# A cross-attention and quantised FFN kernel: FFN weights prepared in the background of the attention tiles, transposed by DMA

**Profile.** One profiled execution on the slowest core, in us unless ns is written; L12 is line 12 of the kernel. 1 busy time (PEld: TensorE's weight loads), 2 busy tenths in 40 slices (PEclk: granted clock), 3 DMA queues, 4 the chain that ended last, 5 costly groups with the idle time before them and its releaser, 6 DMA issues.

```text
span 692.3 us, 10589 instructions
## 1 busy us (share of the span) xinstructions
PE 626.8 (91%) x3392; PEld 411.1 (59%) x3416; DVE 544.8 (79%) x1035; ACT 422.0 (61%) x1154; POOL 178.1 (26%) x135
## 2 busy tenths in 40 slices
PE   5567699999999999999999795999999999799996
PEld 3356676877868778687786654444444444334442
DVE  2968657798787987879786677688889888776996
ACT  3744874957759577595775841554655654399700
POOL 4753433415435153441633500000000000001000
PEclk9969899999999999999999997799999999989999
DMA  8942330031311213110014011211111013349758
GB/s 286 392 169 64 119 123 1 30 97 58 123 62 47 84 53 121 61 61 31 30 62 183 2 62 62 74 62 61 62 62 58 2 54 144 138 167 289 134 109 182
DMA packets 16657, 68.89 MB, mean 100 GB/s; under 512 B 1755, under 2 KB 2267, under 8 KB 11240
## 3 DMA queue, kind: packets, MB, share of 16 engines
q1 hardware_dynamic: 15432, 60.78, 23.9%
q0 software_dynamic: 1184, 7.61, 5.8%
HBM read 45.83 MB, written 22.55 MB: 99 GB/s over the span
## 4 chain that ended last, share of the span: by engine, by line
PE 73%; DVE 11%; ACT 6%; DMA 5%; issue 2%; SPq 1%; DVEq 0%; POOL 0%
PE ps L1373 19%; PE ps L1151 18%; PE ps L1233 12%; PE ps L1210 8%; PE ps L1408 7%; PE ps L1224 5%; ACT pr L550 3%; DMA gu_stage<-w_gate 2%; DMA out<-x1in 2%; PE ps L1167 2%; PE ps L1398 1%; DVE kbd L751 1%; DVE wamax L718 1%; PE ps L1323 1%; DVE oT L829 1%
## 5 line engine op out<-in xcount | busy, mean ns | idle before, releaser
L1373 PE MATMUL ps<-xqT,wguT 128*128 128x512 bf16 x687 | 155.7, 383 | 2.2 <-DVE xqT L1014 1.0
L550 ACT ACTIVATE pr<-ps,nmx 128x77 f32<-128x77 f32 x512 | 136.4, 371 | 15.2 <-DVE nmx L805 12.5
L1373 PEld LDWEIGHTS ps<-xqT,wguT 128*128 128x128 bf16 x704 | 68.1, 99 | 86.4 <-DVE hs L1040 4.0
L672 ACT ACTIVATE sg<-ps,sgu_x 128x512 f32<-128x512 f32 x88 | 60.5, 687 | 77.8 <-PE ps L1373 75.3
L1233 PE MATMUL ps<-wo,oT 128*128 128x512 f32 x384 | 98.8, 404 | 5.4 <-DVE oT L829 5.2
L444 POOL TENSOR_TENSOR pr<-pr,inv 128x616 f32<-128x616 f32 x64 | 77.8, 1217 | 78.7 <-DVE inv L816 78.7
L1151 PE MATMUL ps<-xT,wq 128*128 128x512 f32 x384 | 97.1, 402 | 0.5 <-DVE xT L790 0.5
L1233 PEld LDWEIGHTS ps<-wo,oT 128*128 128x128 f32 x384 | 70.5, 191 | 22.5 <-DVE oT L829 8.1
L1151 PEld LDWEIGHTS ps<-xT,wq 128*128 128x128 f32 x384 | 71.3, 192 | 14.6 <-DVE xT L790 0.8
L1151 PE MATMUL ps<-kbd,qT 128*128 128x308 f32 x384 | 67.0, 323 | 6.2 <-ACT pr L550 4.4
L1408 PE MATMUL ps<-wdT,wguT 128*128 128x512 bf16 x302 | 68.9, 388 | 4.0 <-DVE wguT L1079 3.7
(11 more groups left out here) (132 smaller groups left out, 860.1 us busy)
## 6 DMA issues: line engine op xcount, KB each, us to landing
xin<-x SPq DMA_DIRECT2D x8, 1024.0 KB, 6.5
res<-x SPq DMA_DIRECT2D x8, 1024.0 KB, 4.8
out<-res SPq DMA_DIRECT2D x8, 1024.0 KB, 4.2
x1in<-out SPq DMA_DIRECT2D x8, 1024.0 KB, 4.8
out<-x1in POOLq DMA_DIRECT2D x7, 1024.0 KB, 8.0
h_dram<-hst SPq DMA_DIRECT2D x22, 256.0 KB, 2.0
hs<-h_dram SPq DMA_DIRECT2D x2, 2816.0 KB, 11.3
pr<-w_down SPq DMA_DIRECT2D x3, 704.0 KB, 13.3
```

Of the source, the lines that this page charges most:

```text
L550: m = act.activation(pr[:, k, h * KEYS:(h + 1) * KEYS], src, ACT.Exp, bias=nmx[:, k, h:h + 1], scale=-1.0, **sums)
L672: done(act.activation(sg[:, n % 2, :], ps[:, 2 * GU_BANK[n], :], ACT.Silu, scale=sgu_x[:, it:it + 1]), "silu")
L1373: m = pe.matmul(ps[:, 2 * GU_BANK[n] + part, :], wguT[:, k, part * I + it * P:part * I + (it + 1) * P], xqT[:, par, k, :], start=(k == 0), ...
```

**Starting point.**

| | us |
|---|---|
| median of 3 runs (lowest, highest) | 695.75 (693.4, 695.92) |
| the profiled execution, and its span | 693.98, 692.3 |
| busy in the span: TensorE, VectorE, ScalarE, GpSimd | 626.8, 544.8, 422.0, 178.1 |
| mean granted TensorE clock, share of full speed | 0.962 |
| preparation: start to the first block of scores reduced | 76.5 |
| DMA traffic, mean of 0 to 17 us and of 17 to 35 us | 284 GB/s, 393 GB/s |
| one attention tile in the middle of the stage | 43 |

**Task.**

```python
# x: (2, 2048, 512), ctx: (2, 77, 512), 16 heads of 32; w_gate, w_up: (1408, 512); w_down: (512, 1408)
def fq_w(w):                       # one scale for each row of w
    s = max(abs(w), axis=1) / 127
    return clip(round(w / s), -128, 127) * s
def fq_a(a, clip_factor):          # one scale for the whole tensor
    s = sigmoid(clip_factor) * max(abs(a)) / 127
    return clip(round(a / s), -128, 127) * s

q = layernorm(x) @ Wq.T + bq;  k = ctx @ Wk.T + bk;  v = ctx @ Wv.T + bv     # split into heads
x = x + softmax(q @ k.T / sqrt(32)) @ v @ Wo.T + bo
xq = fq_a(layernorm(x), clip_x)
h = fq_a(silu(xq @ fq_w(w_gate).T) * (xq @ fq_w(w_up).T), clip_down)
out = x + h @ fq_w(w_down).T
```

**Patch.** At first only x, the context, the attention's weights and biases are loaded. w_gate and w_up come as one input and are handled in 11 jobs of 256 rows, w_down in 4 jobs of 128 rows, two jobs to an attention tile, each in one of two halves of a new buffer `stage`: load, row maxima and scales (VectorE, at the end of the tile), scale and round (GpSimd, at its end of the tile), conversion to bf16 (ScalarE, in the first half of the next tile, behind the exponentials of k = 2 and k = 3), a DMA transpose out of and into SBUF, and then the next load into that half. The last two w_down jobs are finished in the gate stage. TensorE and ScalarE no longer transpose and copy weights.

`kbd`, the block diagonal K, is half as wide (154 columns instead of 308): each product of scores over 128 rows and 308 columns becomes two over 64 rows and 154 columns, into neighbouring PSUM banks. The K and V projections use other banks, and V of the second batch is projected within the first tile. GpSimd's tile loop is unrolled.

```diff
+HK = GK // 2
-        kbd = sb(s1, "kbd", [P, B, 2, KT, GK], F32R)
+        kbd = sb(s1, "kbd", [P, B, 2, KT, HK], F32R)
+        stage = sb(s1, "stage", [P, 2, I], F32)
...
@@ block.sync @@
+            def load_w(t, u):
+                if is_pair(t, u):
+                    sp.dma_start(stage[:, u, 0:2 * C].rearrange("p (m c) -> p m c", m=2),
+                                 pick(wgu_v, number(sp, t * 2 + u - 1))).then_inc(sem(f"ld_w{u}"), 16)
+                else:
+                    r = down_rows(t, u)
+                    sp.dma_start(stage[:, u, :], w_down[r * P:(r + 1) * P, :]).then_inc(sem(f"ld_w{u}"), 16)
+            def turn_w(t, u):
+                sp.wait_ge(sem("w_bf"), job_number(t, u))
+                w = stage[:, u, :].bitcast(BF16)
+                if is_pair(t, u):
+                    for m in range(2):
...
+                        sp.dma_start_transpose(dst, w[:, m * C:(m + 1) * C]).then_inc(sem(f"turned{u}"), 16)
+                else:
+                    r = down_rows(t, u)
+                    sp.dma_start_transpose(wdT[:, :, r * P:(r + 1) * P], w[:, 0:I]).then_inc(sem(f"turned{u}"), 16)
...
                     if not (first and par == 0):
+                        for u in range(2):
+                            if not (first and u == 0):
+                                turn_w(t - 1, u)
                         store_x1(behind, t - 1, 1 - par)
+                        for u in range(2):
+                            if not (first and u == 0):
+                                pairs_turned(t - 1, u)
+                            load_w(t, u)
@@ block.gpsimd, end of a tile @@
                 if not last:
                     ln1(t + 2)
+                if not (last and par):
+                    for u in range(2):
+                        if not (first and par == 0 and u == 0):
+                            w_round(t, u)
@@ block.scalar, tile @@
                     exps(t, k, 1)
+                    if k >= 2 and not first and not (begin and k == 2):
+                        w_whole(t - 1, k - 2)
@@ block.vector @@
+            def w_max(t, u):
...
+                landed(dve, f"ld_w{u}", t + u)
+                job = job_number(t, u)
+                done(dve.tensor_reduce(wmax[:, u, 0:n], w, AX.X, ALU.max, apply_absolute_value=True), "w_max")
+                dve.wait_ge(sem("w_max"), job)
+                done(dve.reciprocal(wrcp[:, u, 0:n], wmax[:, u, 0:n]), "w_rcp")
+                dve.wait_ge(sem("w_rcp"), job)
+                done(dve.tensor_scalar(winv[:, u, 0:n], wrcp[:, u, 0:n], QMAX, None, ALU.mult), "w_inv")
...
@@ block.vector, end of a tile @@
+                if not last:
+                    for u in range(2):
+                        if not (first and par == 0 and u == 0):
+                            w_max(t, u)
@@ block.vector, gate stage @@
+                        if first and par == 0 and it in (6, 8):
+                            w_max(TILES - 1, it // 8)
@@ block.tensor, scores @@
                 for g in (2 * hf, 2 * hf + 1):
-                    m = products(ps[:, s_bank(k, hf) + g % 2, 0:GK], 1,
-                                 lambda a, _: qT[:, a, g, k * P:(k + 1) * P], lambda b, _: kbd[:, par, b, g, :])
+                    for s, (a, b) in enumerate(((0, 0), (1, 0), (0, 1))):
+                        for r in range(2):
+                            rows = slice(P // 2 * r, P // 2 * (r + 1))
+                            m = pe.matmul(ps[:, s_bank(k, hf) + r, g % 2 * HK:(g % 2 + 1) * HK],
+                                          qT[rows, a, g, k * P:(k + 1) * P], kbd[rows, par, b, g, :],
+                                          start=(s == 0), stop=(s == 2))
@@ block.tensor, ahead of the first tile @@
             for k in range(KT):
                 x_T(0, 0, k)
-            for j in range(IT, IT + 4):
-                w_T(j)
-
+            pe.wait_ge(sem("ld_wv"), 16)
+            v_proj(0, 2)
             pe.wait_ge(sem("w_split"), 1)
-            q_proj(0, 0)
-            for j in range(IT + 4, IT + 7):
-                w_T(j)
...
+            for g in range(KT):
                 q_proj(0, g)
```

More of the change, by code:

```diff
@@ L134, in build @@
         half = sb(top, "half", [P, SUBS], F32)
+        wmax = sb(top, "wmax", [P, 2, 2], F32)
+        wrcp = sb(top, "wrcp", [P, 2, 2], F32)
+        winv = sb(top, "winv", [P, 2, 2], F32)
         ps = top.enter_context(nc.psum_tensor("ps", [P, 8, 512], F32))
@@ L171, in build @@
         top.enter_context(s0)
-        sb(s0, "under_stage", [P, 4, SUBS, C], F32)
-        gu_stage = sb(s0, "gu_stage", [P, 6, 4, C], F32)
+        sb(s0, "under_raw", [P, 4, 2, SUBS, C], F32)
+        kv_raw = sb(s0, "kv_raw", [P, 2, KT, C], F32)
         s0.close()
@@ L196, in col, with job_number, is_pair, down_rows @@
             return cst[:, c:c + 1]
-        ctx_sb = res[:, 1, :, :].rearrange("p s c -> p (s c)")[:, 0:KT * B * KEYS].rearrange("p (k n) -> p k n", k=KT)
+        ctx_sb = dev[:, :, :].rearrange("p s c -> p (s c)")[:, 0:KT * B * KEYS].rearrange("p (k n) -> p k n", k=KT)
         ctx_k = pr[:, 0, 0:KT * B * KEYS].rearrange("p (k n) -> p k n", k=KT)
[L201 to L209, removed]
+        wk_raw, wv_raw = kv_raw[:, 0, :, :], kv_raw[:, 1, :, :]
+        wq_raw, wo_raw = res[:, 0, :, :], res[:, 1, :, :]
+        PAIRS = I // P
+        def job_number(t, u):
+            return t * 2 + u
+        def is_pair(t, u):
+            return not isinstance(t, int) or 1 <= t * 2 + u <= PAIRS
+        def down_rows(t, u):
+            return t * 2 + u - PAIRS - 1
+        GU_TRANSPOSES = [5 * 2, 6 * 2]
         block = top.enter_context(nc.Block())
@@ L252, in build @@
         GU_AGO = [next(d for d in range(1, 2 * IT) if GU_BANK[n - d] == GU_BANK[n]) for n in range(2 * IT)]
[L254 to L289, removed]
         @block.sync
         def _(sp):
+            sp.dma_start(xin[:, 0, :, :], x_v[0, 0]).then_inc(sem("ld_x0"), 16)
             sp.dma_start(bqk[:, 1, :], bk).then_inc(sem("ld_bk"), 16)
@@ L297, in _ @@
             sp.dma_start(wk_raw, WkT.rearrange("(k p) n -> p k n", p=P)).then_inc(sem("ld_wk"), 16)
+            sp.dma_start(wq_raw, WqT.rearrange("(k p) n -> p k n", p=P)).then_inc(sem("ld_wq"), 16)
             sp.dma_start(pT[:, 0, :], bv.partition_broadcast(KEYS)).then_inc(sem("ld_bv"), 16)
             sp.dma_start(wv_raw, WvT.rearrange("(k p) n -> p k n", p=P)).then_inc(sem("ld_wv"), 16)
[L301 to L305, removed]
@@ L318, in _ @@
[L318 to L325, removed]
+            sp.dma_start(xin[:, 1, :, :], x_v[0, 1]).then_inc(sem("ld_x1"), 16)
@@ L328, in store_x1, with pairs_turned @@
+            def pairs_turned(t, u):
+                sp.wait_ge(sem(f"turned{u}"), (t + u) * 32 if not isinstance(t, int) else min(t + u, 5 + u) * 32
+                           + max(0, t - 5) * 16)
+            load_w(0, 1)
             def store_x1(row, t, par):
@@ L343, in body @@
                     after(sp, "abs_dev", t - 2)
-                    if first and par == 0:
-                        sp.wait_ge(sem("w_T"), NW)
+                    if first:
+                        sp.wait_ge(sem("w_split"), par + 1)
                     if not first:
@@ L365, in _, with load_y @@
             sp.wait_ge(sem("scale_x"), 2)
+            def load_y(i, par):
+                ahead = number(sp, i + 1)
+                after(sp, "int2", i * 2 + par)
+                sp.dma_start(x1in[:, par, :, :], pick(out_v[:, par], ahead)).then_inc(sem(f"ld_y{par}"), 16)
+            load_y(0, 0)
+            load_y(0, 1)
+            for u in range(2):
+                turn_w(TILES - 1, u)
+            sp.wait_ge(sem("w_scale"), KT)
+            sp.dma_start(swd_dram, swd[:, :]).then_inc(sem("st_swd"), 16)
+            sp.wait_ge(sem("st_swd"), 16)
             sp.dma_start(sw_pk[:, :], swd_dram.rearrange("p k -> (p k)").partition_broadcast(P))\
               .then_inc(sem("ld_sw"), 16)
-            with sp.Fori(0, TILES // 2 - 1) as i:
+            with sp.Fori(1, TILES // 2 - 1) as i:
                 for par in range(2):
-                    ahead = number(sp, i + 1)
-                    after(sp, "int2", i * 2 + par)
-                    sp.dma_start(x1in[:, par, :, :], pick(out_v[:, par], ahead)).then_inc(sem(f"ld_y{par}"), 16)
+                    load_y(i, par)
             for t in range(SLOTS, TILES):
@@ L413, in _, with w_round @@
             pool.wait_ge(sem("half"), 1)
[L415 to L419, removed]
+            def w_round(t, u):
+                pool.wait_ge(sem("w_inv"), job_number(t, u))
+                for m in range(2 if is_pair(t, u) else 1):
+                    w = stage[:, u, m * C:(m + 1) * C] if is_pair(t, u) else stage[:, u, :]
+                    ins = pool.tensor_scalar(w, w, winv[:, u, m:m + 1], ROUND, ALU.mult, ALU.add)
+                done(ins, "w_round")
             def ln1(t):
@@ L457, in w_trail @@
                     .then_inc(sem("w_split"), 1)
[L459 to L464, removed]
```

(141 more changed lines are left out.)

65 lines of the change are left out of this document (11 added, 54 removed).

**Estimate beforehand.** It took the late end of preparation and, in the tiles, TensorE's chain with ScalarE as full in the scores half as the bounds: 695.75 - 38 + 23 + 2 = 683, with friction 685 us, 80% between 668 and 712.

**Effect.** The kernel now needs 0.67% more time.

The changed kernel takes 699.87 us (median of 4 runs, 699.42 to 699.92) against 695.06 us of the kernel before, measured beside it (median of 4): a ratio of 1.0067 with a 95% interval of 1.0052 to 1.0082. It is 0.7% slower. The profiled execution took 699.9 us with a span of 698.2 us, and the mean granted TensorE clock was 0.952.

A forecast was written before the change was run, and what follows sets the result against it.

The forecast's parts named there:

- the two jobs between the last o_trail and the next score reduction: VectorE, end of each attention tile: two weight jobs of 1.75 us go straight into the chain, 3.5 us a tile, 23 us.
- ScalarE's conversion: Scores half of an attention tile: the weights' conversion adds 1 us on ScalarE, set against its small slack.
- the DMA transposes would fit: Background weight jobs: the DMA transposes have about 19 us between conversion and the next use, and were taken to fit.
- pairs of 64-row products run side by side: Scores on TensorE: a pair runs side by side; if weight loads ran one after another, 3.7 us a tile, 711 us.
- 38 us gained: Preparation: with 26 weight blocks removed ahead of the first tile, the first score reduction comes near 38 us, not 76.48.
- 2 us of friction: Whole kernel: the terms sum to 683 us, and some friction makes the forecast 685.
- The gate stage: Gate stage: the two last weight jobs finished there add 2 us.
- the cheaper scores: First half of an attention tile: scores as side-by-side 64-row pairs are worth little, because ScalarE holds that half.

**Why the prediction was wrong.**

The forecast was 685 us, and the kernel took 699.87, 4.8 us more than before in place of 10 less.

**The main cause.** The shorter preparation brings 28.6 us, 10 less than forecast, and the background work takes it back, most of it by VectorE's maxima of the weights at the end of an attention tile, where every other engine waits for VectorE's next step. With the maxima left out the kernel took 675.5 us, 24.4 less, which is 19 us faster than the kernel before (694.38). With all work kept and only its place changed it took 686.1 us. So the change does not fail for what it adds in total, but for where a good half of it stands.

**What was right.** The forecast put 3.5 us a tile and 23 us in all on the two jobs between the last o_trail and the next score reduction. The middle tiles grew by 3.84 us each, 23.0 us over six. The place and the mechanism held, but that the two 23s agree is luck: by the kernel without the maxima they are 3.04 us a tile, 18 us over six, and with the 1.3 us by which tile 0 fell there 20 us; ScalarE's conversion, which the forecast had put at nothing, fills the gap. That the DMA transposes would fit held: with maxima and conversion gone, a tile took 43.16 us against 42.95 before, with all loads and transposes still in it. That pairs of 64-row products run side by side held too: the two of a pair start 3 to 4 ns apart and run for some 270 ns each, and 24 of them took 1.57 us, where 12 of 128 rows and twice the columns had taken 1.94. The Trainium skill, "TensorE: Matmul & The Clock Gate", section "Part 3: Packing small matmuls — row/col tiling", says that products in different row groups overlap; the trace agrees.

**The step that failed: "38 us gained".** The first reduction came at 47.89 us and not at 38. The sum had Wq at 12 us, 7 us of splitting, four projections of 3.10 us and a block of scores; these named terms make 33 us, and the 5 us up to 38 had no name. Wq landed at 15.28 us, and its trailing part was ready at 24.4 us instead of 19: ScalarE began the split only at 17.94, behind the first four pieces of K, since TensorE had waited for Wk until 12.5 us. Then came what the sum left out. The V projection used to run while weights were loading; now its first batch took 4.7 us ahead of the query projection, and its second 5.3 us in the midst of tile 0's scores. With V cut to a quarter, the first reduction came 4.2 us earlier and tile 0 was 3.2 us shorter; of the 4.2 us, 1.8 were gained ahead of the last quarter of the query projection, and the rest in a shorter wait and a higher clock behind it. The query projection took 16 us in place of 12.4, with a wait of 2.5 us for VectorE and its last 12 products at 4.6 us, at a granted clock of 0.63 behind that wait. The preparation and tile 0 together thus brought 22.3 us; without the 1.6 us that tile 0 gave back when both maxima and conversion were left out, and which the forecast had among the jobs, 23.9 us. That is 14 us less than forecast, where the whole error was 14.9. The other terms were some 5 us too low, but the forecast's 2 us of friction and a profiled execution of the kernel before that lay 1.8 us under its median make up for most of that.

**Two smaller terms.** The conversion on ScalarE was set against slack. It cost 0.64 us a tile, 3.8 us over six, as the kernel with the conversion cut showed. The gate stage was put at 2 us and took 4.7: there the job passes VectorE, GpSimd and ScalarE one after another, and ScalarE, which takes its steps in order, waits 3.93 us for GpSimd ahead of a copy that TensorE needs. TensorE stood still for 2.94 us and then did 8 products at nearly half the clock (0.44 us each in place of 0.23), an estimated 1.7 us more: together about the 4.7. With maxima and conversion both out, the gate stage was at 170.6 us, as before (170.2).

**The reason that was wrong without harm.** The forecast called the cheaper scores worth little because ScalarE holds the first half of a tile. In the kernel before, with the new scores alone, the time moved by 0.2% and a middle tile did not get shorter, but since TensorE lost in the next products (2.96 us for 12, before 2.74) what it won in the scores (1.50, before 1.70). In the changed kernel, where the maxima delay the exponentials, the chain of the first half does run through ScalarE.

**What to carry to other kernels.**

Work moved into the background costs nothing only in an engine's idle time, and idle time is a matter of place: ask at each insertion which engine the chain waits for at that moment, since here 3.5 us on VectorE went into the tile nearly whole at its end. In the kernel before, VectorE was busy for 21.72 of the last 22.90 us of a tile and for 13.59 of the first 19.65, and ScalarE the other way round (11.44 and 19.20 us); with the background work of each moved to its less busy half, over half of the added time went away. When a long preparation is cut, list what was hidden in its waits (here the V projection and the statistics of the next tile) and add it to the new sum, because it comes to light, here in part at a lower clock (V's first batch took 4.66 us, and 3.45 where the clock was full). A hand-over through three engines that each work in order looks better spread over as many slots as it has engines; for the gate stage no run tried it.

**What the runs showed of the hardware.**

A step of 4 elements on VectorE took 2.38 us in place of 0.17. The timeline of the changed kernel in the preparation:

```profile
33.94 2.46 DVE L756 BATCH_NORM_STATS2 stats<-xin 128x6 f32<-128x512 f32 x4
34.73 4.57 POOL L464 TENSOR_TENSOR wo<-res,wo 128x2048 fp32r<-128x2048 f32 x1 [10.29 <-ACT wo L513]
...
36.95 2.38 DVE L766 TENSOR_SCALAR var<-mv 128x4 f32<-128x4 f32 x1
```

It ended at 39.33, with GpSimd's instruction, which ended at 39.30; the statistics on VectorE before it ran at their usual 0.67 us each beside the same GpSimd instruction. The Trainium skill, "SBUF — State Buffer", section "SBUF: two separate sides", says that VectorE's faster modes and GpSimd share a pair of ports which one of them holds for its whole instruction; this row agrees. So does the trace with V cut, where the step began at 35.17 us and ended at 36.50, with the GpSimd instruction ending at 36.47. Here it lay in the chain, ahead of VectorE's second step on q, for which TensorE waited.

64-row weight loads are cheap: 24 took 1.41 us, 59 ns each, where 12 loads of 128 rows had taken 1.71, 143 each. But the full products behind the 64-row ones took 0.22 us longer, nearly all of it in the first of the 12, and that gave the whole win back.

TensorE's clock fell at some of the late boundaries, but not at every one. In the window 190.0 to 195.3 us of the changed kernel, behind waits of 0.63 and 1.21 us, the granted clock was 0.68 (a part of it at 1.2 GHz, the rest at 2.4), and 12 products took 4.61 us where they otherwise take 3.0. The same happened at 237.79 us, behind a wait of 1.71 us, but not at 284.50 and 331.27, behind 1.21 and 1.27. It cost little there, since the chain of that half runs through ScalarE: the two middle tiles with such a stretch near their start took 47.17 and 46.71 us, the other four 46.15 to 47.23.
